# Tree sums for the quantiser's scales, three score buffers and a new order of side tiles in a fused attention and ternary feed-forward kernel

## What was changed

- The sums of |w| no longer read the weights with one strided reduction. They add halves of the tiles that `absolute` wrote: five `tensor_tensor` additions for a pair, ten for a tile of the down projection, in a new f32 buffer Tr; `bd` and the constant of `reduce_db` carry 1/128 for 1/64, since the tiles hold 2|w|. A tile of the down projection is passed through `absolute` twice, once for its sum and once for `quantise` (units 0 to 3 and 4 to 7).
- In the gate and up stage VectorE sums pair j+2 at the end of iteration j, and scales and quantises pair j+1 in the same iteration, before the gate product of j's first half; `scale_sum(j+1)` stands in the middle of the first matmul group. ScalarE's order changes with it.
- The scores get a third PSUM buffer (banks 0 to 5). The products with V lose their own banks 4 and 5 and share banks 6 and 7 with the key and value tiles; they come after pieces 5 (second half of the head before) and 9. Key and value tiles come after other pieces.
- Four tiles of Wo get buffers of their own and are loaded during the last heads; three are multiplied with 15 heads before the last product with V. Pairs 0 to 3 are loaded later and in another order. Banks of the Wo, gate and up, and down projection products are renumbered.
- The identity matrix for the first transposes is loaded first, under a semaphore of its own.

```diff
 
-    return {0: 0, 1: 1, 2: 2, 4: 3}.get(p)
-
-
-def v_tiles_after(h, p):
+    return {2: 0, 4: 1, 6: 2, 8: 3}.get(p)
+
+
+def v_tile_after(h, p):
 
     g, m = h // 4, h % 4
-    if m == 0 and 1 <= g and 4 <= p:
-        return [16 * g + 8 + p - 4]
-    if m and g < 3:
-        first = {1: {10: 0, 11: 1}, 2: {6: 2, 9: 3, 10: 4},
-                 3: {6: 5, 9: 6, 10: 7}}[m]
-        if p in first:
-            return [16 * (g + 1) + first[p]]
-    return []
-
...
+    if g == 0:
+        first, at = 16 + 2 * m, (10, 11)
+    elif m == 0:
+        first, at = 16 * g + 8, (6, 7, 9, 10, 11)
+    elif m == 1:
+        first, at = 16 * g + 13, (0, 1, 2)
+    elif g < 3:
+        first, at = 16 * g + 16 + 4 * (m - 2), (1, 7, 10, 11)
+    else:
+        return None
+    return first + at.index(p) if p in at else None
...
-PQ_AFTER = {5: [(0, 0), (0, 1)], 8: [(0, 2)], 10: [(0, 3)], 12: [(1, 0)],
-            13: [(1, 1)], 15: [(1, 2)], 17: [(1, 3)], 19: [(2, 0)],
-            21: [(2, 1)], 24: [(2, 2)], 26: [(2, 3)]}
-
-O_REDUCE = {1: 0, 4: 1, 7: 2, 10: 3}
-O_QUANT = {2: 0, 5: 1, 8: 2, 11: 3}
+        if _p == 5 and _h:
+            B_NO[_h - 1] = _n
+            _n += 1
+        if _p == 9:
+            A_NO[_h] = _n
+            _n += 1
+B_NO[NH - 1] = _n
+LAST_KV = max(K_NO[(NH - 1, 3)], max(V_NO.values()))
+
+
+PQ_AFTER = {5 + 7 * t + max(0, x - 1): [(t, x)] if x else [(t, 0), (t, 1)]
+            for t in range(3) for x in (7, 6, 5, 4, 3, 2, 0)}
+
+O_REDUCE = {4: 0, 7: 1, 10: 2, 13: 3}
...
@@ -157,6 +171,8 @@
     Wq = [at("Wq_%d" % i, 2048, BF16, o=H0 + 104 * KB + i * 4 * KB)
           for i in range(6)]
     Wo = [at("Wo_%d" % i, 2048, BF16, o=H0 + i * 4 * KB) for i in range(4)]
+    WoE = [at("WoE_%d" % i, 2048, BF16, o=R0 + (28 + 4 * i) * KB)
+           for i in range(4)]
     xr = [at("xr_%d" % i, TQ, F32, o=H0 + (16 + 4 * i) * KB) for i in range(2)]
     ast = [at("ast_%d" % i, TQ, F32, o=H0 + (24 + 4 * i) * KB)
            for i in range(2)]
...
@@ -192,29 +208,42 @@
 
     XT4 = XT[:, :].rearrange("p (u k t) -> p u k t", u=2, k=16)
 
+    def wo_tile(db):
+        return WoE[db] if db < 4 else Wo[db % 4]
+
     def ob(db):
-        return ((6, 7), (0, 1), (2, 3))[db % 3]
+        return ((0, 1), (2, 3), (4, 5))[db % 3]
 
     def pb(db):
-        return 2 * (db % 3)
+        return (2, 0, 4)[db % 3]
+
+    def gb(hf):
+        return 2 - 2 * hf
+
+    def score_tile(gp, n):
+        return PS[:, (gp % 3) * 1024:(gp % 3) * 1024 + n]
+
+    def sum_bank(j):
+        return (6 if j < 4 else 4) + j % 2
 
     def s_unit(u):
 
-        if u < 4 * NPQ:
-            t, x = u // 4, u % 4
-            return Apq[u % 2], PQ[t % 2], 2048 * x, 16, 128, t % 2
-        u2 = u - 4 * NPQ
+        if u < 8 * NPQ:
+            t, x = u // 8, u % 4
+            return Apq[u % 2], PQ[t % 2], 2048 * x, 16, 128, t % 2, 4 * t + x
+        u2 = u - 8 * NPQ
         if u2 < 2 * NPAIR:
             j, x = u2 // 2, u2 % 2
-            return A[u % 2], W[(j + 1) % 4], 2048 * x, 8, 256, j % 2
-        t, x = NPQ + (u2 - 2 * NPAIR) // 4, (u2 - 2 * NPAIR) % 4
-        return A[u % 2], WP[t % 3], 2048 * x, 16, 128, t % 2
-
-    names = (["cst", "eps_set", "ln_bn", "ln_st", "ln_sd", "ln_rs", "ln_nm", "ln_xn",
+            return (A[u % 2], W[(j + 1) % 4], 2048 * x, 8, 256, j % 2,
+                    4 * NPQ + u2)
+        t, x = NPQ + (u2 - 2 * NPAIR) // 8, u2 % 4
+        return (A[u % 2], WP[t % 3], 2048 * x, 16, 128, t % 2,
+                2 * NPAIR + 4 * t + x)
+
...
@@ -368,26 +398,31 @@
             e.wait_ge(pq_st[1], 16)
             load_wk(1)
             for h in range(14):
-                if h in (5, 9):
-                    e.wait_ge(S["f_mm"], V_NO[16 * (h // 4) + 15] + 1)
-                    load_wv(h // 4 + 1)
                 if h == 0:
                     e.wait_ge(S["q_mm"], 36)
                 else:
                     e.wait_ge(S["f_mm"], K_NO[(h, 3)] + 1)
                 load_wk(h + 2)
-            e.wait_ge(S["f_mm"], N_FILL)
-            for db in range(4):
-                load_wo(db)
-            e.wait_ge(pq_st[0], 32)
-            load_pair(0)
+                if h >= 10:
+                    e.wait_ge(pq_st[0], 32)
+                    load_wo(h - 10)
+                if h in (5, 9):
+                    e.wait_ge(S["f_mm"], V_NO[16 * (h // 4) + 15] + 1)
+                    load_wv(h // 4 + 1)
+            e.wait_ge(S["f_mm"], LAST_KV + 1)
             for s in range(6):
                 e.wait_ge(pt[s], 16 * 32)
+            load_pair(0)
+            load_wo(4)
+            load_wo(5)
             load_pair(1)
-            load_pair(2)
+            load_wo(6)
+            load_wo(7)
             e.wait_ge(S["s_mm"], 12 * NH)
             load_pair(3)
-            for db in range(4, 16):
+            e.wait_ge(S["o_mm"], 1)
+            load_pair(2)
+            for db in range(8, 16):
                 load_wo(db)
             for j in range(4, NPAIR):
                 e.wait_ge(S["gu_mm"], 2 * (j - 4) + 2)
...
@@ -426,10 +461,10 @@
                              ).then_inc(S["v0_ev"], 1)
 
             def absolute(u):
-                a, w, c, _g, _f, _b = s_unit(u)
+                a, w, c, _g, _f, _b, _n = s_unit(u)
                 unit_loaded(e, u)
                 if u >= 2:
-                    e.wait_ge(S["qo"], u - 1)
...
@@ -473,7 +508,7 @@
                     AF.Identity, bias=bqs[:, c8:c8 + 1], scale=-SCL
                 ).then_inc(S["q_ev"], 1)
                 for t, x in PQ_AFTER.get(n, ()):
-                    absolute(4 * t + x)
+                    absolute(unit_of_db(t, x))
 
             def evict_k(h, tg, src, done):
                 dst = Kt[h % 2][:, :].rearrange(
...
@@ -482,11 +517,19 @@
                     dst, src.rearrange("p (u i r) -> p u i r", u=2, i=2),
                     AF.Identity, bias=bk[:, h:h + 1]).then_inc(done, 1)
 
-            e.wait_ge(S["qo"], 4 * NPQ)
+            e.wait_ge(S["af"], 8 * NPQ)
             for tg in range(4):
                 e.wait_ge(S["q_mm"], 33 + tg)
-                evict_k(0, tg, bank(tg), S["q_ev"])
+                evict_k(0, tg, bank(4 + tg), S["q_ev"])
             e.wait_ge(pq_st[1], 16)
+
+            def evict_pv(h, half, f):
+                e.wait_ge(S["f_mm"], f + 1)
+                e.activation(
+                    QO[:, h * TQ + 512 * half:h * TQ + 512 * half + 512],
+                    bank(6 + f % 2), AF.Identity, bias=bv[:, h:h + 1]
+                ).then_inc(S["f_ev"], 1)
+
             for h in range(NH):
...
@@ -496,8 +539,8 @@
                         e.wait_ge(pt[gp % 6], 16 * (gp // 6))
                     c = gp % 24
                     e.activation(Pr[gp % 6][:, 0:n],
-                                 PS[:, (gp % 2) * 1024:(gp % 2) * 1024 + n],
-                                 AF.Exp, bias=Mn[:, c:c + 1], scale=-1.0,
+                                 score_tile(gp, n), AF.Exp,
+                                 bias=Mn[:, c:c + 1], scale=-1.0,
                                  accum_out=Ls[:, c:c + 1]
                                  ).then_inc(S["ex"], 1)
                     if first:
@@ -511,25 +554,18 @@
                         f = K_NO[(h + 1, tg)]
                         e.wait_ge(S["f_mm"], f + 1)
                         evict_k(h + 1, tg, bank(6 + f % 2), S["f_ev"])
-                    for v in v_tiles_after(h, p):
+                    v = v_tile_after(h, p)
+                    if v is not None:
                         f = V_NO[v]
...
                         e.wait_ge(S["f_mm"], f + 1)
                         e.activation(Vr[v % 24][:, :], bank(6 + f % 2),
                                      AF.Copy).then_inc(S["f_ev"], 1)
-                    if p == 3 and h:
-                        e.wait_ge(S["pvb_mm"], h)
-                        e.activation(
-                            QO[:, (h - 1) * TQ + 512:h * TQ], bank(5),
-                            AF.Identity, bias=bv[:, h - 1:h]
-                        ).then_inc(S["pvb_ev"], 1)
-                    if p == 8:
-                        e.wait_ge(S["pva_mm"], h + 1)
-                        e.activation(
-                            QO[:, h * TQ:h * TQ + 512], bank(4), AF.Identity,
-                            bias=bv[:, h:h + 1]).then_inc(S["pva_ev"], 1)
-            e.wait_ge(S["pvb_mm"], NH)
-            e.activation(QO[:, 15 * TQ + 512:16 * TQ], bank(5), AF.Identity,
-                         bias=bv[:, 15:16]).then_inc(S["pvb_ev"], 1)
+                    if p == 5 and h:
+                        evict_pv(h - 1, 1, B_NO[h - 1])
+                    if p == 9:
+                        evict_pv(h, 0, A_NO[h])
+            evict_pv(15, 1, B_NO[15])
+            e.wait_ge(S["o_mm"], 4)
             for j in range(4):
                 absolute(unit_of_pair(j, 0))
...
                     silu(j - 1, 1)
+                    square(j - 1, 1)
                 if 4 <= j + 2 < NPAIR:
                     absolute(unit_of_pair(j + 2, 0))
```

(220 more changed lines are left out.)

33 lines of the change are left out of this document (17 added, 16 removed).

## The program it belongs to

```python
def ternary_quant(w, g=64):                     # per group of 64 weights
    w_g = w.astype(bf16).reshape(-1, g)
    scale = clip(mean(abs(w_g), -1), 1e-8)
    return (clip(round(w_g / scale), -1, 1) * scale).reshape(w.shape)

xn = layernorm(x)                               # x: (4, 2048, 2048) f32
q = (xn @ Wq + bq).reshape(b, h, t, dh)         # 16 heads of 128, no transpose
k, v = heads(xn @ Wk + bk), heads(xn @ Wv + bv)
attn = softmax(q @ k.T * scale + causal) @ v
attn = attn @ Wo + bo
gu = xn @ ternary_quant(w_gate_up).T            # 2 * 8192 rows of 2048
h = silu(gate) * up
ffn = rms_norm(h) @ ternary_quant(w_proj).T     # 2048 rows of 8192
out = x + attn + ffn
```

## Baseline

| | |
|---|---|
| median of 3 runs | 2611.55 us (2608.23 to 2613.98) |
| profiled execution | 2604.68 us; slowest core's span 2603.1 us (cores 2584.8 to 2603.1) |
| PE busy | 2264.5 us, 87% |
| DVE busy | 1980.1 us, 76% |
| ACT busy | 936.2 us, 36% |
| first and last matmul of the gate and up pairs begin near | 1014 us and 2086 us |
| matmuls of the down projection from about | 2095 us to 2597 us |
| mean granted TensorE clock of the cores | 0.965 to 0.969 of full |

### Its profile

One profiled execution on the slowest core, in us unless ns is written; L12 is line 12 of the kernel. 1 busy time (PEld: TensorE's weight loads), 2 busy tenths in 40 slices (PEclk: granted clock), 3 DMA queues, 4 the chain that ended last, 5 costly groups with the idle time before them and its releaser, 6 DMA issues.

```text
span 2603.1 us, 30344 instructions; the slowest of 8 cores (2584.8 to 2603.1 us)
## 1 busy us (share of the span) xinstructions
PE 2264.5 (87%) x10432; PEld 1022.6 (39%) x10432; DVE 1980.1 (76%) x1956; ACT 936.2 (36%) x1141; POOL 74.4 (3%) x143
## 2 busy tenths in 40 slices
PE   4899798997995689888888888888888999888888
PEld 2444343443442234333433334333343444333333
DVE  5485663654646463999999999999999729999995
ACT  4687453443544210333333333333333212222220
POOL 0000000000000000000000000000000000000000
PEclk9999899998996899999999999999999999999999
DMA  7872454435436674333333333333333245434430
GB/s 198 187 145 84 88 89 83 79 69 99 85 64 114 131 196 127 65 65 65 58 58 63 65 65 60 58 62 65 65 64 56 60 130 109 107 92 101 95 79 33
DMA packets 186868, 232.88 MB, mean 89 GB/s; under 512 B 158048, under 2 KB 158304, under 8 KB 173664
## 3 DMA queue, kind: packets, MB, share of 16 engines
q0 software_dynamic: 20016, 136.32, 28.9%
q1 hardware_dynamic: 164400, 77.85, 11.6%
q10 hardware_dynamic: 2304, 16.78, 1.9%
HBM read 300.12 MB, written 23.07 MB: 124 GB/s over the span
## 4 chain that ended last, share of the span: by engine, by line
DVE 49%; PE 32%; issue 10%; DMA 7%; ACT 1%; DVEq 1%; SPq 0%; ACTq 0%; POOLq 0%
DVE RS L654 17%; PE PS L846 12%; DVE A L625 8%; DVE A L623 8%; DVE RS L637 7%; PE PS L947 6%; PE PS L991 3%; PE PS L914 3%; PE PS L905 2%; PE PS L1024 2%; DMA PTB<-P 2%; DVE W L628 2%; PE PS L925 2%; PE PS L878 2%; DMA xr<-xres 2%
## 5 line engine op out<-in xcount | busy, mean ns | idle before, releaser
L991 PE MATMUL PS<-XT,W 128*128 128x512 bf16 x4096 | 906.8, 380 | 0.0
L991 PEld LDWEIGHTS PS<-XT,W 128*128 128x128 bf16 x4096 | 401.2, 98 | 485.6 <-issue 3.8
L1024 PE MATMUL PS<-Hb,WP 128*128 128x512 bf16 x2048 | 455.7, 386 | 46.5 <-DVE WP L628 46.5
L654 DVE TENSOR_REDUCE RS<-W 128x256 f32<-128x4096 bf16 x64 | 457.4, 7147 | 0.0
L1024 PEld LDWEIGHTS PS<-Hb,WP 128*128 128x128 bf16 x2048 | 202.3, 99 | 299.6 <-issue 67.6
L542 ACT ACTIVATE sl<-PS 128x512 bf16<-128x512 f32 x128 | 76.5, 597 | 590.8 <-PE PS L991 590.8
L433 ACT ACTIVATE A<-W 128x2048 bf16<-128x2048 bf16 x128 | 243.2, 1901 | 74.0 <-DVE W L628 74.0
L498 ACT ACTIVATE P<-PS,Mn 128x1024 bf16<-128x1024 f32 (+1 forms) x192 | 172.9, 901 | 221.9 <-DVE Mn L724 210.5
L724 DVE TENSOR_REDUCE Mn<-PS 128x1 f32<-128x1024 f32 (+1 forms) x192 | 183.9, 958 | 89.2 <-PE PS L878 73.8
L625 DVE TENSOR_TENSOR A<-A,sc 128x2048 bf16<-128x2048 bf16 x180 | 220.5, 1225 | 19.1 <-DVE A L623 0.5
L846 PE MATMUL PS<-XT,Wk 128*128 128x512 bf16 x1024 | 233.9, 382 | 0.0
(11 more groups left out here) (77 smaller groups left out, 1583.2 us busy)
## 6 DMA issues: line engine op xcount, KB each, us to landing
W<-wgu POOLq DMA_DIRECT2D x64, 1024.0 KB, 8.1
WP<-wp POOLq DMA_DIRECT2D x13, 2048.0 KB, 13.6
xf<-x_kv ACTq DMA_DIRECT2D x16, 1024.0 KB, 6.6
Wv_sb<-Wv POOLq DMA_DIRECT2D x16, 512.0 KB, 14.1
Wk<-Wk POOLq DMA_DIRECT2D x16, 512.0 KB, 5.3
Wo<-Wo POOLq DMA_DIRECT2D x16, 512.0 KB, 9.5
xr<-xres SPq DMA_DIRECT2D x16, 512.0 KB, 8.1
accd<-ast SPq DMA_DIRECT2D x16, 512.0 KB, 7.2
```

Of the source, the lines that this page charges most:

```text
L654: e.tensor_reduce(RS[j % 2][:, :], W[(j + 1) % 4][:, :].rearrange("p (c f) -> p f c", f=256), AX.X, AL.add, apply_absolute_value=True).the ...
L991: ii = e.matmul(bank(2 * hf + gu), w[:, k * 256 + gu * 128:k * 256 + gu * 128 + 128], XT4[:, 0, k, hf * 512:hf * 512 + 512], start=(k == 0 ...
L1024: ii = e.matmul(bank(pb(db) + hf), WP[db % 3][:, c * 128:(c + 1) * 128], Hb[:, c * TQ + hf * 512:c * TQ + hf * 512 + 512], start=(c == 0), ...
```

## Expected

VectorE's order was taken to set the feed-forward pace, with TensorE expected to set it after the change. Savings of 105 + 42 + 35 + 20 + 13 = 215 us gave 2396 us, range 2345 to 2465.

## Timing with the edit

Change in run time: -7.8%.

The changed kernel takes 2408.2 us in the median, and the kernel before 2611.05 us: a ratio of 0.9219, with a 95% interval of 0.9200 to 0.9237. That is some 203 us less (200 us between the two profiled executions); the forecast was 2396 us, from 2345 to 2465. The profiled execution took 2404.7 us; its slowest core spans 2403.1 us.

The account below looks back on a forecast made before the run.

Parts of the forecast that it names:

- The tree costs 4.8 us: Gate and up pairs, VectorE: three additions of 1024, one of 512, one of 256 columns cost about 4.8 us, 2.3 us less.
- The forecast's two fears: Dependent bf16-into-f32 additions cost as much as the strided sum; V products sharing banks stall attention 30 us: 2640 us; slower 0.03.
- TensorE then sets the pace of the pairs: Gate and up pairs: with the cheaper tree VectorE falls to about TensorE's level, and TensorE is expected to set the pace.
- the gain of 105 us: Pairs: TensorE's idle share, 12% of some 1015 us or 120 us, counted as 105 because VectorE leaves small bubbles.
- The down projection gains 42 us: Down projection: idle share 12% of 400 us, 48 us, counted as 42 because VectorE stays about even with TensorE.
- A third score buffer gives 35 us: Attention: TensorE lost 59 us to score buffers not freed by the exponentials; a third buffer gives back about 35.
- Early Wo tiles and cheaper sums give 20 us: Around the Wo projection: early Wo tiles and cheaper sums should give 20 us.
- The early identity gives 13 us: Program start: TensorE waited 35.7 us for constants; the early identity gives back perhaps 13, the rest being the load of x.

## Review

### Why the gain came, and which steps of the forecast failed

**The main cause.** Of the 200 us, 99 us come from the 64 gate and up pairs, and there two parts of the change work only together. VectorE's sum of a pair's absolute values was one strided reduction of 7.15 us over the weights; it became five additions, 4.8 us in all, over the tiles that ScalarE writes for the quantiser anyway. And the order of the pairs was changed so that those tiles are there when the sum wants them. The pair stage took 1081.7 us before, 1081.7 us with the new order and the strided sum put back, 1083.8 us with the tree and the old order, and 982.4 us with both. With the tree and the old order on VectorE and TensorE, but ScalarE's absolute values moved ahead of and right behind the silu, it took 990.3 us. So once the tree is there, an early enough place for ScalarE's tiles is worth 94 us by itself, with VectorE and TensorE in their old order. The changed kernel gets the same result, and 8 us more, in another way: by its timeline, VectorE sums a pair at the end of the iteration, when the first tile is written and the second follows 0.45 us late, and scales it in the next one. Which engine's part of the changed order does this was not separated.

**Why the tree alone gave nothing.** It turned ScalarE's output from something needed late into something needed first. In the old order ScalarE stood idle 6.8 us for TensorE's products ahead of a silu, with the absolute values behind it in its fixed order; the tree waited 0.79 us for its first tile and 1.16 us for its second. From the start of that first wait to the ready sum passed 7.06 us (1405.30 - 1398.24), where the strided reduction took 7.15 us. So the turn was 16.97 us (1416.00 - 1399.03), as long as before (16.98 us, 1314.97 - 1297.99). The Trainium skill states under "PSUM — Partial Sum Buffer", section "Engine vs sequencer instructions", that ScalarE's queue is a strict FIFO; the trace agrees, as the first tile of absolute values, whose buffer was free, stood behind that silu.

**"The tree costs 4.8 us": right.** An addition of 1024 columns took 1.219 us from bf16 and 1.225 us from f32, one of 512 0.692 us. The Trainium skill gives (N+151)/0.96 ns for an f32 addition under "VectorE: DVE Perf Modes", section "The TRN2 errata — SBUF-src ops pay a fixed extra latency per instruction", an estimate of 1224 ns for 1024; the trace agrees. Additions that wait for each other started 1.33 us apart, though, so a chain costs about 0.1 us a link more than its busy time; with that and a wait of 0.45 us for the second tile, the changed kernel's sum took 5.54 us from the start of its first addition. The forecast's two fears, additions as dear as the strided sum and attention stalled by the shared banks, did not come true: attention gained 55.6 us.

**"TensorE then sets the pace of the pairs": wrong, yet the gain of 105 us was near the measured 99.** VectorE's loop of 15.37 us still sets it; TensorE waited 0.45 us in each turn, 36 us in all, for the sums. With one addition left out of the tree (a quarter of the sums missing) TensorE ran without a gap, at 14.64 us a pair, and the kernel took 2363.5 us. The forecast took TensorE's floor from its busy share between waits, 88%, or 15 us of a 17 us turn, and that was 0.3 us too high. From TensorE's true floor the gain would have been 60 x (16.98 - 14.64) = 140 us, of which VectorE's pace kept back 42 us: two errors met, and the near size is luck.

**"The down projection gains 42 us": 31 us.** The step that failed is the tree of a down projection tile, counted at about 10 us, or 4 us less than the reduction. Its busy time is 10.0 us, but from the start of the first to the end of the tenth pass 11.9 us (2075.12 - 2063.26; the reduction took 14.2 us), since they pay 0.1 us each for depending on each other and the second waits 1.04 us for ScalarE:

```profile
2063.26 1.22 DVE L677 TENSOR_TENSOR Tr<-A 128x1024 f32<-128x1024 bf16 x1
...
2065.53 1.23 DVE L682 TENSOR_TENSOR Tr<-Tr,A 128x1024 f32<-128x1024 f32 x1 [1.04 <-ACT A L468]
```

VectorE's turn fell from 32.85 us (2238.90 - 2206.05) to 30.49 us (2093.75 - 2063.26). A tile's 128 matmuls take TensorE 27.8 us at full clock, and it waits for VectorE's quantised tile: by the timeline VectorE sets the pace here too, not TensorE. With the strided reduction put back the stage took 509.3 us again, against 476.9 us.

**"A third score buffer gives 35 us": too low.** Attention shrank by 55.6 us. With the third buffer alone taken away it took 39 to 44 us more. The forecast counted only TensorE's waits for score buffers, and these fell about as it said (53 to 29 us in attention, and 55 us with two buffers). It left out TensorE's clock: along with fewer waits the mean granted clock of attention rose from 0.93 to 0.97 (0.95 with two buffers), and TensorE was busy for 512 us and not 524 us (522 us with two buffers). The remaining 12 to 17 us go with the new places of the side tiles and of the products with V: the kernel before waited 21 us for PTB in attention, and neither the changed kernel nor the one with two buffers did. No run tried those places one by one.

**"Early Wo tiles and cheaper sums give 20 us": 18.5 us.** No run split this, and the two stages do not begin alike: before, the first Wo product stood within the last head. The wait for the first Wo tile, 12.6 us, is gone; VectorE still waited 39.8 us for tiles of xr (22.6 us before).

**"The early identity gives 13 us": 7 us.** TensorE no longer stands still 35.7 us for the constants, but then waits 34.8 us for normalised x, in four waits that follow the loads of x. No run tried it alone.

**Left out of the sum: 11.4 us lost in the Q projection and first keys.** The three tiles quantised early pass ScalarE twice, once for their sum and once for quantising, at 2.2 us each, beside evictions of Q at 2.5 us. In the changed kernel ScalarE's evictions of Q come 4.1 us apart, where TensorE makes a product in 3.46 us. On one core TensorE then waits 9.8 us for the last of them before the first keys, and takes 15.5 us for these keys, and not 14.0 us, as its clock stands at 0.50 just behind the wait. On the slowest core its clock was lower within the Q projection, which took 116.7 us and not 110.7 us, and so it waited only 4.7 us. With the strided reduction for these tiles put back, the stage took 124.3 us, as before (125.4 us).

### What to carry to other kernels

When one engine's operation is rebuilt to read another engine's output, check in the same edit that the output comes in time: move it forward in the producer's program order, or the use of it back in the consumer's. Here the cheaper sum gained nothing while ScalarE's absolute values stood behind work that waits for TensorE and VectorE asked for them at once. Judge a part of a change by adding and by removing it, since the shorter sum and the new order each measured zero alone and both together 99 us. And take an engine's floor from a run in which nothing holds it up, not from its busy time in a stretch with waits.

### What the runs showed of the hardware

The strided sum was dear on VectorE: the reduction of 4096 bf16 elements with a stride of 256 took 7.15 us, or 1.75 ns an element, while a minimum over 1024 contiguous f32 elements took 1.22 us, 1.2 ns each. One over 512 took 0.69 us, so a further element costs 1.04 ns there, and 4096 of them would take about 4.4 us, an estimate from these two. No run summed the same elements without the stride, so how much of the difference is the stride's is open. The Trainium skill calls `tensor_reduce` an operation of the 1× mode, under "VectorE: DVE Perf Modes", section "The perf-mode tier table (the rule you actually need)"; one element a cycle of its 0.96 GHz would be an estimate of 4.3 us here, and the measurement decides for 7.15 us.

TensorE's clock can fall behind a short wait. In the down projection of the changed kernel TensorE waited 1.97 us for a quantised tile, until 2094.08 us, and the granted clock of the stretches around it reads:

```profile
2090.00:2094.00 4.00, 2.11 (x10) 0.78 (x8) 3.79 (x5) 1.99 (x2) 0.53 (x1) 1.00 0.34 47
2094.00:2096.00 2.00, 1.92 (x7) 0.82 (x8) 0.97 (x1) 2.00 (x2) 0.00 (x0) 0.74 0.85 164
2096.00:2098.00 2.00, 2.00 (x6) 0.69 (x5) 1.89 (x2) 1.64 (x1) 0.00 (x0) 0.50 0.73 156
```

The level of 0.50 is 1.2 GHz; matmuls then come 0.43 us apart, and the tile's 128 took 29.47 us where the next tile's took 27.79 us at 1.00. So the wait of 1.97 us cost 1.7 us more. The length of the wait does not decide this alone. A wait of 1.36 us until 2124.92 us left the clock at 1.00, but so did one of 2.11 us in the pairs of the kernel before (until 1305.40 us). In the kernel with the tree and the old order, one of 2.05 us was followed by 1.00 on one core and by 0.50 on another.
